# Layer-norm stages: scaling of the rows on GpSimd instead of VectorE, and five groups of token tiles instead of four

**Profile.** How to read it: one execution, slowest core, us unless ns; L and a number is a source line. 1 busy time by engine, 2 the same in 40 slices (tenths; PEclk the granted TensorE clock), 3 DMA queues, 4 the chain that set the end, 5 groups by cost and what they waited for, 6 DMA issues and landing times. The chain is left out here.

```text
span 1168.7 us, 18875 instructions
## 1 busy us (share of the span) xinstructions
PE 914.7 (78%) x6106; PEld 742.1 (64%) x6107; DVE 626.6 (54%) x1587; ACT 489.1 (42%) x1320; POOL 232.3 (20%) x261
## 2 busy tenths in 40 slices
PE   3606999999998770599999995187978229999996
PEld 2405888888886660367666663165658118889985
DVE  4517788888886531122222221645644766666663
ACT  0004889988886120132332321232113034566452
POOL 1300111111110006000000001603500113543532
PEclk9855999999998865799999998577755558999998
DMA  7293000000000902210100101340006104555421
GB/s 230 63 321 143 1 1 0 0 0 0 0 0 5 291 1 76 73 36 28 35 31 31 36 22 39 95 159 1 0 17 178 38 21 117 118 150 157 113 30 21
DMA packets 58113, 78.27 MB, mean 67 GB/s; under 512 B 9618, under 2 KB 49458, under 8 KB 57786
## 3 DMA queue, kind: packets, MB, share of 16 engines
q1 hardware_dynamic: 48474, 60.18, 16.3%
q0 software_dynamic: 9600, 17.61, 7.1%
HBM read 57.17 MB, written 22.69 MB: 68 GB/s over the span
## 5 line engine op out<-in xcount | busy, mean ns | idle before, releaser
L697 ACT ACTIVATE probs<-psum,neg_max 128x165 f32<-128x165 f32 x384 | 139.7, 483 | 23.3 <-DVE neg_max L600 22.5
L362 PE MATMUL psum<-ident,xn 120*128 120x120 f32 x176 | 44.6, 402 | 94.1 <-DVE xn L342 94.1
L1214 ACT ACTIVATE e_hT<-psum,b1T 128x128 f32<-128x128 f32 x224 | 60.8, 383 | 118.8 <-PE psum L1170 118.7
L600 DVE TENSOR_REDUCE neg_max<-psum 128x3 f32<-128x495 f32 x128 | 85.4, 668 | 42.4 <-PE psum L487 40.6
L1161 PE MATMUL psum<-w,e_xT 128*128 x224 | 104.9, 611 | 1.7 <-DVE e_xT L1228 0.7
L1179 PE MATMUL psum<-w,e_hT 128*128 x448 | 103.0, 384 | 2.0 <-ACT e_hT L1214 2.0
L1179 PEld LDWEIGHTS psum<-w,e_hT 128*128 128x128 f32 x448 | 86.2, 193 | 25.8 <-issue 15.1
L362 PEld LDWEIGHTS psum<-ident,xn 120*128 120x128 f32 x176 | 34.6, 239 | 98.2 <-DVE xn L342 97.5
L1871 PE MATMUL psum<-e_xT,e_w_parts 128*128 128x512 f32 x384 | 93.2, 402 | 2.1 <-DVE e_xT L1938 2.1
L1884 PE MATMUL psum<-e_w_parts,e_hT_high 128*128 128x256 f32 x512 | 93.9, 284 | 0.0
L1234 DVE COPY e_u<-psum 128x512 f32<-128x512 f32 x56 | 38.7, 692 | 91.3 <-PE psum L1161 91.3
(11 more groups left out here) (260 smaller groups left out, 1926.8 us busy)
## 6 DMA issues: line engine op xcount, KB each, us to landing
w<-in_w SPq DMA_DIRECT2D x16, 1024.0 KB, 12.8
expert_w<-in_w SPq DMA_DIRECT2D x16, 1024.0 KB, 7.8
expert_rows<-zero_row SPq DMA_DIRECT2D x1, 3584.0 KB, 17.5
e_x<-expert_rows SPq DMA_DIRECT2D x28, 128.0 KB, 2.0
expert_outs<-e_y POOLq DMA_DIRECT2D x28, 128.0 KB, 2.0
out<-h SPq DMA_DIRECT2D x1, 2640.0 KB, 15.5
patches<-in_patches SPq DMA_DIRECT2D x2, 864.0 KB
h<-h SPq DMA_DIRECT2D x2, 720.0 KB, 8.5
```

Of the source, the lines that this page charges most:

```text
L362: last = pe.transpose(ps[:, XB + t % BANKS, c * TP:(c + 1) * TP], m.xn[:, t, c * 128:(c + 1) * 128], m.ident[0:TP, 0:TP])
L600: dve.tensor_reduce(nmax[:, u % 4, :], ps[:, ST + u % 4, 0:3 * SEQ] .rearrange("p (s t) -> p s t", s=3), AX.X, ALU.max, negate=True)\
L697: x = act.activation(p[:, u % 4, :, s], ps[:, ST + u % 4, s * SEQ:(s + 1) * SEQ], ACT.Exp, bias=nmax[:, u % 4, s:s + 1])
L1214: last = act.activation(hT[:, f * 4 + c, :], ps[:, TB + f, c * 128:(c + 1) * 128], ACT.Gelu, bias=b1T[:, bass.ds(e * FK + f * 4 + c, 1)])
```

**Timings so far.**

| | before |
|---|---|
| median of 3 runs | 1170.92 us (1169.23 to 1178.9) |
| profiled execution, its own time | 1170.42 us |
| its span | 1168.7 us |
| PE busy | 914.7 us (78%) |
| DVE busy | 626.6 us (54%) |
| ACT busy | 489.1 us (42%) |
| POOL busy | 232.3 us (20%) |
| mean granted clock of TensorE | 0.846 |

**Reference program.**

```python
def _layernorm(x, axis=-1, eps=1e-05):
    m = jnp.mean(x, axis=axis, keepdims=True)
    v = jnp.var(x, axis=axis, keepdims=True)
    return (x - m) / jnp.sqrt(v + eps)
```

**Modification.** The scaling of the rows moves from VectorE to a GpSimd program of its own, which waits for the inverse deviation of a group and then scales its tiles. In _2 this program follows the gathers that GpSimd issues. The last six tiles are two groups of three (`NORM_GROUPS`); loads, gathers and stores keep the four groups. VectorE now makes the statistics of a tile right after its source, and inverts the deviation of group g - 1 after the second tile of group g.

```diff
--- before.py
+++ after.py
@@ -25,6 +25,7 @@
 PT, NPT = 2 * NPATCH, B // 2
 KP = PATCH // 128
 GROUPS = (range(0, 5), range(5, 11), range(11, 16), range(16, 22))
+NORM_GROUPS = (range(0, 5), range(5, 11), range(11, 16), range(16, 19), range(19, 22))
 DK = D // 128
 NH, HD = 16, 16
 LAT = 64
@@ -302,7 +303,8 @@
             sem(n + tag) for n in ("eps_set", "h", "st", "mv", "std", "rstd", "xn", "xp", "xT"))
         ps = m.ps
         XB, BANKS = 2, 4
-        last_group = len(GROUPS) - 1
+        last_group = len(NORM_GROUPS) - 1
+        loaded_at = {ts.start: g for g, ts in enumerate(GROUPS)}
         with nc.Block() as block:
             if on_sync is not None:
                 @block.sync
@@ -320,33 +322,27 @@
 
 
                 def statistics(g):
-                    if source is None:
-                        dve.wait_ge(m.h_in[g], 16)
-                    else:
-                        for t in GROUPS[g]:
+                    for i, t in enumerate(NORM_GROUPS[g]):
+                        if source is not None:
                             source(dve, t, h_ready)
-                    for t in GROUPS[g]:
-                        if source is not None:
                             dve.wait_ge(h_ready, t + 1)
+                        elif t in loaded_at:
+                            dve.wait_ge(m.h_in[loaded_at[t]], 16)
                         dve.bn_stats(st[:, t, :], m.h[:, t, :]).then_inc(st_done, 1)
-                    for t in GROUPS[g]:
+                        if i == 1 and g >= 1:
+                            invert(g - 1)
+                    for t in NORM_GROUPS[g]:
                         dve.wait_ge(st_done, t + 1)
                         dve.bn_aggr(mv[:, t, :], st[:, t, :]).then_inc(mv_done, 1)
 
-                def scale(g):
-                    a, b = GROUPS[g].start, GROUPS[g].stop
+                def invert(g):
+                    a, b = NORM_GROUPS[g].start, NORM_GROUPS[g].stop
                     dve.wait_ge(std_done, g + 1)
                     dve.reciprocal(rstd[:, a:b], std[:, a:b]).then_inc(rstd_done, 1)
-                    dve.wait_ge(rstd_done, g + 1)
-                    for t in GROUPS[g]:
-                        dve.tensor_scalar(m.xn[:, t, :], m.h[:, t, :], mv[:, t, 0:1], rstd[:, t:t + 1],
-                                          ALU.subtract, ALU.mult).then_inc(xn_ready, 1)
-
-                statistics(0)
-                for g in range(last_group):
-                    statistics(g + 1)
-                    scale(g)
-                scale(last_group)
+
+                for g in range(last_group + 1):
+                    statistics(g)
+                invert(last_group)
 
             @block.tensor
             def _(pe):
@@ -369,13 +365,13 @@
                         use_pe(pe, t)
 
 
-                for t in (*GROUPS[0], *GROUPS[1]):
+                for t in (*NORM_GROUPS[0], *NORM_GROUPS[1]):
                     make(t)
                 for g in range(last_group + 1):
-                    ahead = list(GROUPS[g + 2]) if g + 2 <= last_group else []
-                    for n, t in enumerate(GROUPS[g]):
+                    ahead = list(NORM_GROUPS[g + 2]) if g + 2 <= last_group else []
+                    for n, t in enumerate(NORM_GROUPS[g]):
                         turn(t)
-                        for later in ahead[n * len(ahead) // len(GROUPS[g]):(n + 1) * len(ahead) // len(GROUPS[g])]:
+                        for later in ahead[n * len(ahead) // len(NORM_GROUPS[g]):(n + 1) * len(ahead) // len(NORM_GROUPS[g])]:
                             make(later)
                         if t >= 2:
                             use(t - 2)
@@ -385,22 +381,31 @@
             @block.scalar
             def _(act):
                 def deviation(g):
-                    a, b = GROUPS[g].start, GROUPS[g].stop
+                    a, b = NORM_GROUPS[g].start, NORM_GROUPS[g].stop
                     act.wait_ge(mv_done, b)
                     act.activation(std[:, a:b], mv[:, a:b, 1], ACT.Sqrt, bias=eps[:, 0:1]).then_inc(std_done, 1)
 
-                def keep(g):
-                    for t in GROUPS[g]:
-                        act.wait_ge(xp_ready, t + 1)
-                        act.copy(m.xT[:, :, t * TP:(t + 1) * TP],
-                                 ps[:, XB + t % BANKS, 0:DK * TP].rearrange("p (c t) -> p c t", c=DK)).then_inc(xT_ready, 1)
+                def keep(t):
+                    act.wait_ge(xp_ready, t + 1)
+                    act.copy(m.xT[:, :, t * TP:(t + 1) * TP],
+                             ps[:, XB + t % BANKS, 0:DK * TP].rearrange("p (c t) -> p c t", c=DK)).then_inc(xT_ready, 1)
 
                 act.wait_ge(eps_set, 1)
                 deviation(0)
                 for g in range(last_group):
                     deviation(g + 1)
-                    keep(g)
-                keep(last_group)
+                    for t in NORM_GROUPS[g]:
+                        keep(t)
+                for t in NORM_GROUPS[last_group]:
+                    keep(t)
+
+            @block.gpsimd
+            def _(pool):
+                for g in range(last_group + 1):
+                    pool.wait_ge(rstd_done, g + 1)
+                    for t in NORM_GROUPS[g]:
+                        pool.tensor_scalar(m.xn[:, t, :], m.h[:, t, :], mv[:, t, 0:1], rstd[:, t:t + 1],
+                                           ALU.subtract, ALU.mult).then_inc(xn_ready, 1)
 
 
 def attend0(nc, sem, m):
```

**Effect.** Slower: a run takes 1.3% more time than it did.

| | before | after |
|---|---|---|
| median | 1174.89 us (4 runs, 1169.23 to 1178.9) | 1188.12 us (4 runs, 1187.4 to 1194.36) |
| ratio | | 1.013, 95% interval 1.0072 to 1.0188 |
| profiled execution: own time, span | 1170.42, 1168.7 us | 1187.4, 1185.7 us |
| POOL busy | 232.3 us | 339.3 us |
| DVE busy | 626.6 us | 603.0 us |

The kernel became slower by 1.3%. The runs of before fall into two groups about 10 us apart (1169 to 1171 and 1179 us), and the trace before is of one near 1170; the traces are therefore compared stage by stage.

The account below looks back on a forecast made before the run. The gain was to come from TensorE's waits for normed tiles in the projection stage. Projection -10.5, first -0.5, combine +2.8 and router +0.5 summed to -7.7 us, giving 1163 us, range 1154 to 1180.

Parts of the forecast that it names:

- the interpolation of the price: Length of one GpSimd scaling, taken as 0.60 us, from a copy (about 0.54 for 256) and a two-input operation (0.72).
- 44 p - 34.1: Whole kernel: sum of four stage changes in us, p being one GpSimd scaling's length; -7.7 us at p = 0.60.
- The way to a slower kernel: First and combine stage lose 9 and 12 us if p is 1.02, about 1182 us; little weight, slower by over 1% 0.11.
- First stage, forecast 0.5 us shorter: GpSimd starts near 86.55, needs 13.2 us and ends at 99.8, where VectorE's scaling ended at 100.31.
- Combine stage, forecast 2.8 us longer: GpSimd scales only after issuing all 22 gathers, ending at 768.6 against 765.76 before.
- Projection stage, forecast 10.5 us shorter: TensorE starts about 3.5 us earlier, without two 3 us holes; its 1.1 to 1.45 us per tile hides GpSimd's scaling.
- Router stage, forecast 0.5 us longer: TensorE at half clock sets 1.1 us per tile; first tile no earlier, first ScalarE copy a little later.

**Why the prediction was wrong.**

A time 7.7 us shorter was forecast, 1163 us within 1154 to 1180; the kernel took 1188.12 us, 1.3% more than before.

**The main cause is the price of one scaling on GpSimd: 1.218 us measured, against 0.409 on VectorE and 0.60 assumed.** In the first stage that alone sets the end: GpSimd scales 22 tiles in 26.48 us without a gap, and the stage takes 30.8 us instead of 18.6. With the new order kept and only the scaling put back on VectorE, this stage took 18.9 us, the combine stage 42.9 instead of 58.4, and the whole kernel 1160.42 instead of 1188.12 us. With the old order kept and only the scaling moved to GpSimd, the kernel took 1210.57 us. The two runs and the two traces make a table of the four stages (us):

| stage | before | order alone | engine alone | both |
|---|---|---|---|---|
| first | 18.6 | 18.9 | 32.5 | 30.8 |
| projection | 55.0 | 38.0 | 62.0 | 41.5 |
| combine | 42.1 | 42.9 | 58.4 | 58.4 |
| router | 30.0 | 32.0 | 34.4 | 33.8 |
| sum | 145.7 | 131.8 | 187.3 | 164.4 |

The order alone takes 13.9 us off; the engine adds 41.6 on the old order and 32.6 on the new one. These are lengths from one trace of each kernel. Whole runs carry the spread told below as well: by medians, the engine alone made the kernel 30.6 us longer than seven runs of before taken beside it, six of which were near 1180 us.

**The step that failed** is the interpolation of the price between a GpSimd copy (310 ns for 148 columns) and a two-input operation (717 ns for 256). Neither is a bound for a tensor-scalar: on the same 256 columns even the form with one operation and a constant took 845 ns, and the real form, with two operations and two per-row operands, 1216 ns. The one row of the same kind of instruction, 1463 ns for 367 columns, gave 1.02 us in proportion. The forecast set it aside because it compares with zero, and it was the right witness: the multiplying form with constants took 1065 ns for 256 columns. Taken in proportion it was still too low, by about 45 ns against that form and by 151 ns more for the two per-row operands. The forecast's own formula, 44 p - 34.1 (two stages with 22 exposed scalings each), gives + 18.9 us at p = 1.204; the stages gave + 18.7. That they meet so closely is in part luck: the first and the combine stage come out within 0.7 us, but the projection stage gained 3.0 us more than the formula has and the router stage lost 3.3 us more, and the two errors cancel. The way to a slower kernel was thus in the forecast, with 1182 us at p = 1.02, but with far too small a chance, and the range stopped below it.

**First stage, forecast 0.5 us shorter:** 12.1 longer. GpSimd did start early, 2.91 us into the stage, where VectorE's scaling had started at 4.54. But VectorE then made its 22 tiles in 12.17 us (88.14 to 100.31), 0.55 us for each with the statistics between them, and GpSimd needs 1.204 us for each. The head start of 1.6 us is used up at the second tile, which GpSimd has ready 5.3 us into the stage, as VectorE had.

**Combine stage, forecast 2.8 us longer:** 16.3 longer. The queueing behind the gathers was seen rightly: scaling starts 29.5 us into the stage, behind the last gather. But GpSimd then has all 22 scalings ahead of it, and they take 26.76 us; before, VectorE had 11 of the tiles done at that point (at 755.16 us) and the rest by 765.76.

**Projection stage, forecast 10.5 us shorter:** 13.5 shorter. The mechanism holds, an earlier start and no holes between groups: the first transposes come 12.3 us into the stage instead of 16.5, the waits of 3 us ahead of the groups are gone, and TensorE's granted clock in the stage rose from 0.78 to 0.87. It comes from the order and not from GpSimd: with VectorE doing the scaling in the new order, the stage took 38.0 us at a clock of 0.95. TensorE's period per tile, taken as 1.1 to 1.45 us at half clock, was to hide the scaling. Before, 1.1 us is the period of the last tiles at half clock (0.50 from 416.72 to 427.10 us), but 1.45 us is that of the tiles with source products at full clock (1.00 from 407.00 to 412.90 us). GpSimd's 1.2 us was hidden for most tiles with source products. For the last tiles the clock stayed high at first (0.97 from 417.26 to 420.80 us); there TensorE had 0.76 us of work per tile and waited 0.4 to 0.6 us for GpSimd ahead of four of the last six. With the old order and GpSimd the stage took 62.0 us.

**Router stage, forecast 0.5 us longer:** 3.8 longer. TensorE's period of 1.1 us per tile was to set the pace; GpSimd's 1.20 lies above it and set it instead. The order costs something here too: with the new order and VectorE scaling, the stage took 32.0 us against 30.0 before. ScalarE takes the square root of the second group ahead of its first copy. Before, this root came 4.5 us into the stage, ahead of the first transposes; in the new order it came 7.5 us into it, 3 us behind them, and TensorE waited 2.13 us for the copy:

```profile
864.54 0.30 ACT L390 ACTIVATE std<-mean_var,eps 120x6 f32<-120x6 f32 x1 [3.72 <-DVE mean_var L336]
864.75 0.86 ACT L394 COPY xT<-psum 128x240 f32<-128x240 f32 x3
...
865.14 0.97 PE L801 MATMUL psum<-router_w,xT 128*120 128x8 f32 x4 [2.13 <-ACT xT L394]
```

**Not a cause: contention with VectorE.** The 22 scalings took 26.48 us in the first stage, where VectorE was busy for 9.38 of 30.77 us, and 26.48 in the router stage; in the combine stage 26.76. In the first stage VectorE did nothing at all from 104.55 us on, and GpSimd's period stayed at 1.20 us until the end. What became longer was an instruction of VectorE, off the path: its gated sum reads two tiles of SBUF and took 0.44 to 0.48 us while GpSimd gathered, and 0.47 to 0.82 while GpSimd scaled.

```profile
748.68 0.47 DVE L772 SCALAR_TENSOR_TENSOR h<-expert_rows_back,gate,h 120x256 f32<-120x256 f32 x1
...
754.02 0.75 DVE L772 SCALAR_TENSOR_TENSOR h<-expert_rows_back,gate,h 120x256 f32<-120x256 f32 x1 [3.21 <-DMA expert_rows_back<-expert_outs,slot]
...
755.15 0.82 DVE L772 SCALAR_TENSOR_TENSOR h<-expert_rows_back,gate,h 120x256 f32<-120x256 f32 x1
```

The Trainium skill, "GPSIMD Engine Reference", section 1 (Specifications), says that GpSimd shares its SBUF interfaces with VectorE and contends with its instructions that have two SBUF inputs; the rows agree. The Trainium skill, "GPSIMD Engine Reference", section 4.1 (Engine selection), puts GpSimd at about twice VectorE's time for elementwise work with two inputs and near line rate with one. Here the measurement decides otherwise: a one-input tensor-scalar took 1.218 us on GpSimd and 0.409 on VectorE, 3.0 times as long.

**A spread between runs of one kernel.** The runs of before lie near 1169 to 1171 or near 1179 to 1181 us. In the seven taken later, the one of 1168.82 us had a mean granted clock of 0.847 and the six near 1180 had 0.838 to 0.841. The part that moves between the traces is attention 1: 102.45 us at a granted clock of 0.73 before, 101.51 at 0.77 after and 101.20 at 0.75 with the engine alone, but 107.07 at 0.71 with the order alone and 113.70 at 0.65 in a kernel that differs from before only in the projection stage. These are 20 us that begin 60 us into attention 1, of before and then of that kernel (the third number from the end is the clock):

```profile
827.68:847.68 20.00, 18.52 (x97) 13.49 (x97) 14.18 (x19) 4.30 (x8) 11.05 (x10) 0.87 0.00 0
```

```profile
813.74:833.74 20.00, 19.83 (x68) 14.32 (x68) 9.67 (x13) 2.71 (x5) 8.11 (x7) 0.50 0.00 0
```

At the lower of its two levels (1.2 of 2.4 GHz, 0.50) TensorE gets 68 matmuls done where it does 97 at 0.87. No run of before near 1180 us was traced. An estimate from these numbers: with attention 1 at 113.70 us and 0.65 in place of 102.45 and 0.73, the traced run of before would have a span of 1180 us and a mean clock of 0.837, close to the six. So that its spread has this cause is likely, not shown.

**What to carry to other kernels.**

Price a moved instruction by the row that is most like it in kind (the same opcode on the same engine), even if its operands look special, and take a fixed part and a slope from two widths where there are two; rows of other opcodes on that engine bounded nothing here. Before work goes to a second engine to "free" the first, compare that engine's time per item with the period of the consumer: 1.2 us against at most 1.1 us of TensorE's work per tile made the helper the bottleneck in three of four stages. And take a change apart into its engine and its order: here the order alone was worth 13.9 us by the stages, and the engine gave back more than that.

**What the runs showed of the hardware.**

- On GpSimd a float32 tensor-scalar on 256 columns cost 845 ns (one operation, constant), 920 (one, per-row operand), 1065 (two, constants) and 1216 (two, per-row operands), more than the two-input operation's 717 ns.
- In the first stage the granted clock was 0.50 with each order of the work, whether VectorE fed the transposes or GpSimd. In the projection stage it was 0.72 with the old order and GpSimd, 0.78 before, 0.87 after (no waits of 3 us ahead of a group), 0.95 with the new order and VectorE.
- Attention 1, with the same instructions, took 113.70 us at a granted clock of 0.65 and 102.45 us at 0.73: 11 us of the whole kernel.
